# Taking the sums of an image pair one slot ahead of its normalisation

### Which function is being tuned?

```python
def _gn(v, G=32, eps=1e-05):          # mean and variance of a group of 8 channels
    ...
    return ((g - m) / jnp.sqrt(s + eps)).reshape(v.shape)

def _L0_conv_ref(x, conv1_w, conv1_b, mu, conv2_w, bn...):
    x = jnp.einsum('oc,bchw->bohw', conv1_w, x) + conv1_b[None, :, None, None]
    xf = x.reshape(b, c, n)
    x_t = xf.transpose(0, 2, 1)
    m = mu                            # 256 x 32 bases
    for _ in range(3):
        z = jax.nn.softmax(jnp.matmul(x_t, m), axis=2)
        z_ = z / (EPS + z.sum(axis=1, keepdims=True))
        m = _l2norm(jnp.matmul(xf, z_), axis=1)
    rec = jax.nn.relu(jnp.matmul(m, z.transpose(0, 2, 1))).reshape(b, c, h, w)
    return batch_norm(jnp.einsum('oc,bchw->bohw', conv2_w, rec))

def _L1_conv_ref(x, ...):
    g_x, theta_x, phi_x = ...         # three 1x1 convolutions, 256 to 128 channels
    f_div_C = jnp.einsum('bnc,bcm->bnm', theta_x, phi_x) / N
    y = jnp.einsum('bnm,bmc->bnc', f_div_C, g_x)
    return batch_norm(conv1x1(w_w, w_b, y)) + x

x = x + _L0_conv_ref(_gn(x), ...)
x = x + _L1_conv_ref(_gn(x), ...)
```

### What does the change do?

The eight sum passes of a pair leave the first half of its gn slot. They stand in the slot before, four of them between ScalarE's zt copy and norm_x1 of image a, the other four behind the last finish. In the gn slot the four norm_x passes take their place in the first half. TensorE's average, VectorE's group_x and affine_x move up with them, and SyncE's load of the next pair moves ahead of one store and of the four transposes. The sums of squares get a semaphore of their own. Slot -1 keeps its own sums for pair 0 and takes those of pair 1 at its end.

```diff
@@ -225,7 +225,8 @@
         vec_gn1 = steps("vec_gn1", GN_GROUP + ["gscale", "gshift"])
         pool_gn1 = steps("pool_gn1", ["rstd", "xl0", "xl1", "xl2", "xl3"])
         act_sum = steps("act_sum", [f"sum{k}" for k in range(PC)])
-        act_gn1 = steps("act_gn1", [f"sumsq{k}" for k in range(PC)] + [f"xs{k}" for k in range(PC)])
+        act_sq = steps("act_sq", [f"sumsq{k}" for k in range(PC)])
+        act_gn1 = steps("act_gn1", [f"xs{k}" for k in range(PC)])
         act_xh = steps("act_xh", [f"xh{k}" for k in range(PC)])
         pe_gn1 = steps("pe_gn1", ["avg"])
 
@@ -354,17 +355,17 @@
                     store(t * PAIR - 5, 1, 1)
                 if lp:
                     store(t * PAIR - 4, 0, 0)
+                if more:
+
+                    sp.wait_ge(*act_gn1(t + 1, "xs3"))
+                    if not exists(t):
+                        sp.wait_ge(*vec_w(0, "xs3"))
+                    load(t + 2)
+                if lp:
                     store(t * PAIR - 4, 0, 1)
                 if gn:
                     turn_x(t + 1, 0)
                     turn_x(t + 1, 1)
-                if more:
-
-                    sp.wait_ge(*act_gn1(t + 1, "xs3"))
-                    if not exists(t):
-
-                        sp.wait_ge(*vec_w(0, "xs3"))
-                    load(t + 2)
                 if em:
                     residual(t, 1, cv)
                 if lp:
@@ -493,8 +494,10 @@
 
                 if k:
                     act.wait_ge(*act_sum(g - 1, f"sum{k - 1}"))
-                elif exists(g - 2):
-                    act.wait_ge(*act_sum(g - 2, f"sum{PC - 1}"))
+                else:
+                    act.wait_ge(*pe_gn1(g - 1, "avg"))
+                    if exists(g - 2):
+                        act.wait_ge(*act_sum(g - 2, f"sum{PC - 1}"))
                 nc.scalar.activation(junk[:, 0, :], x[:, k, :], ACT.Identity,
                                      accum_out=sum1[:, k, 0:1]).then_inc(act_sum.sem, 1)
 
@@ -502,11 +505,11 @@
 
                 act.wait_ge(x_loaded[k // CT], (g + 1) * 16)
                 if k:
-                    act.wait_ge(*act_gn1(g, f"sumsq{k - 1}"))
+                    act.wait_ge(*act_sq(g, f"sumsq{k - 1}"))
                 elif exists(g - 1):
-                    act.wait_ge(*act_gn1(g - 1, f"sumsq{PC - 1}"))
+                    act.wait_ge(*act_sq(g - 1, f"sumsq{PC - 1}"))
                 nc.scalar.activation(junk[:, 1, :], x[:, k, :], ACT.Square,
-                                     accum_out=sum1[:, k, 1:2]).then_inc(act_gn1.sem, 1)
+                                     accum_out=sum1[:, k, 1:2]).then_inc(act_sq.sem, 1)
 
             def norm_x(g, k, n=N):
 
@@ -571,29 +574,24 @@
                 if cv and em:
                     rec_hi(a, 2)
                     rec_hi(a, 3)
-                if gn:
-                    if not first:
-                        sum_x(g, 0)
-                    sumsq_x(g, 0)
+                if first:
+                    for k in range(PC):
+                        sumsq_x(g, k)
                 if em:
                     exps(t, 1, act_em)
                 if gn and not first:
-                    sum_x(g, 1)
+                    norm_x(g, 0)
                 if em:
                     z_hi(t, 1, act_em)
                 if lp:
                     pg_hi(p, 0)
-                if gn:
-                    sumsq_x(g, 1)
-                    if not first:
-                        sum_x(g, 2)
-                    sumsq_x(g, 2)
+                if gn and not first:
+                    norm_x(g, 1)
+                    norm_x(g, 2)
                 if lp:
                     pg_hi(p, 1)
-                if gn:
-                    if not first:
-                        sum_x(g, 3)
-                    sumsq_x(g, 3)
+                if gn and not first:
+                    norm_x(g, 3)
                 if lp:
                     pg_hi(p, 2)
                 if em:
@@ -606,16 +604,11 @@
                     for k in range(PC):
                         norm_x(g, k, FIRST)
                         x_hi(g, k, FIRST)
-                if gn and not first:
-                    norm_x(g, 0)
                 if lp:
                     pg_hi(p, 3)
                 if lp and not cv:
                     finish(a - 2, 0, t - 2, 2)
                     finish(a - 2, 0, t - 2, 3, 2)
-                if gn and not first:
-                    norm_x(g, 1)
-                    norm_x(g, 2)
                 if cv:
                     rec_hi(b, 0)
                     rec_hi(b, 1)
@@ -633,7 +626,6 @@
                     rec_hi(b, 3)
                 if gn and not first:
                     x_hi(g, 1)
-                    norm_x(g, 3)
                     x_hi(g, 2)
                     x_hi(g, 3)
                 if em:
@@ -641,6 +633,10 @@
 
                         act.wait_ge(*pe_em(t, f"zt{i}"))
                         nc.scalar.activation(zt[:, i, :], ps[:, 4 + i, :].bitcast(F16), ACT.Copy).then_inc(act_em.sem, 1)
+                if t + 2 < B // PAIR:
+                    for k in range(2):
+                        sum_x(g + 1, k)
+                        sumsq_x(g + 1, k)
                 if cv:
                     for ct in range(CT):
                         norm_x1(a, 0, ct)
@@ -673,6 +669,10 @@
                     finish(p, 1, t - 2, 2)
                 if lp and not cv:
                     finish(p, 1, t - 2, 3, 2)
+                if t + 2 < B // PAIR:
+                    for k in range(2, PC):
+                        sum_x(g + 1, k)
+                        sumsq_x(g + 1, k)
                 if cv:
                     norm_x1(b, 1, 0)
 
@@ -1068,10 +1068,14 @@
                     rec_lo(a, 3)
                 if em:
                     normalise(t, 0)
+                if gn:
+                    group_x(g)
                 if cv:
                     add_x(a, 0, 0, t - 1)
                 if em:
                     next_bases(t, 0)
+                if gn:
+                    affine_x(g)
                 if second:
                     batch_norm_roots()
                 if cv:
@@ -1103,12 +1107,8 @@
                     square_u(t, 1)
                 if lp:
                     pg_lo(p, 1)
-                if gn:
-                    group_x(g)
                 if em:
                     normalise(t, 1)
-                if gn:
-                    affine_x(g)
                 if cv:
                     stats_x1(0, 1, 1)
                 if lp:
@@ -1395,7 +1395,7 @@
 
             def average_x(g):
 
-                pe.wait_ge(*act_gn1(g, "sumsq3"))
+                pe.wait_ge(*act_sq(g, "sumsq3"))
                 if exists(g - 1):
                     pe.wait_ge(*act_sum(g - 1, "sum3"))
                 else:
@@ -1514,6 +1514,8 @@
                     result(a - 2, 0, 0, act_out(q, "out3") if lq and em else None)
                 if em:
                     square_norms(t, 0)
+                if gn:
+                    average_x(g)
                 if cv and not em:
                     rebuild(a, 0, 2, None)
                     rebuild(a, 0, 3, None)
@@ -1546,8 +1548,6 @@
                     phi_g(p, 1, 2, None)
                 if em:
                     square_norms(t, 1)
-                if gn:
-                    average_x(g)
                 if cv:
                     conv2(a, 3, None)
                 if lp and cv:
```

More of the change, by code:

```diff
@@ L356, in slot @@
                     store(t * PAIR - 4, 0, 0)
-                    store(t * PAIR - 4, 0, 1)
-                if gn:
-                    turn_x(t + 1, 0)
-                    turn_x(t + 1, 1)
                 if more:
@@ L367, in slot @@
                     load(t + 2)
+                if lp:
+                    store(t * PAIR - 4, 0, 1)
+                if gn:
+                    turn_x(t + 1, 0)
+                    turn_x(t + 1, 1)
                 if em:
```

### What did one profiled run look like?

The page is one execution under the profiler, slowest core; times in us unless marked ns, Lnnn a source line. Parts: engine busy times, 40 slices in busy tenths (PEclk is TensorE's granted clock), DMA queues, the critical chain, the costliest instruction groups (busy, mean ns, idle before and its releaser), DMA issues. The chain is left out here.

```text
span 666.9 us, 19337 instructions
## 1 busy us (share of the span) xinstructions
PE 537.2 (81%) x8202; PEld 381.2 (57%) x8202; DVE 512.1 (77%) x1369; ACT 373.1 (56%) x564; POOL 158.3 (24%) x99
## 2 busy tenths in 40 slices
PE   0253657688999799989998898989997999889876
PEld 0143545366576567656766666666765676545543
DVE  5657758867878887888789788979788878867632
ACT  4415626652677567754885387637865433555242
POOL 0500500260205220431135021612052200221120
PEclk9976658797999999998999899999999999899889
DMA  6570290184018800790049303960185004211012
GB/s 262 91 227 1 41 276 3 65 132 186 2 37 182 258 3 1 203 301 6 3 160 217 132 2 105 176 229 2 23 228 132 2 2 159 74 54 64 31 65 95
DMA packets 80246, 70.63 MB, mean 106 GB/s; under 512 B 67616, under 2 KB 67616, under 8 KB 80032
## 3 DMA queue, kind: packets, MB, share of 16 engines
q1 hardware_dynamic: 80160, 69.39, 37.4%
HBM read 35.83 MB, written 16.78 MB: 79 GB/s over the span
## 5 line engine op out<-in xcount | busy, mean ns | idle before, releaser
L410 POOL TENSOR_TENSOR x_l<-x,x_h 128x1024 f16<-128x1024 f32 x32 | 68.9, 2155 | 87.6 <-ACT x_h L537 86.3
L428 POOL TENSOR_TENSOR x_l<-xs,x_h 128x1024 f16<-128x1024 f32 (+1 forms) x32 | 69.0, 2169 | 77.2 <-ACT x_h L524 77.2
L529 ACT ACTIVATE x<-x,gshift,gscale 128x1024 f32<-128x1024 f32 x32 | 39.6, 1238 | 53.8 <-DVE gshift L863 53.8
L997 DVE SCALAR_TENSOR_TENSOR pg_l<-ps,pg_h 128x512 f16<-128x512 f32 x64 | 43.7, 684 | 32.2 <-ACT pg_h L477 32.2
L477 ACT ACTIVATE pg_h<-ps 128x512 f16<-128x512 f32 x64 | 37.6, 597 | 50.1 <-PE ps L1232 50.1
L1226 PE MATMUL ps<-wpg_h,x_h 128*128 128x256 f16 x256 | 62.3, 282 | 0.0
L1226 PE MATMUL ps<-wpg_l,x_h 128*128 128x256 f16 x256 | 62.1, 281 | 0.0
L1226 PE MATMUL ps<-x_h,a_h 128*128 128x512 f16 x128 | 49.3, 385 | 6.0 <-DVE a_h L1020 5.9
L404 POOL TENSOR_TENSOR rstd<-gv,minus_half 128x2 f32<-128x2 f32 x16 | 11.1, 696 | 168.3 <-DVE gv L827 168.3
L1226 PE MATMUL ps<-mp_h,x_h 128*128 128x32 f16 x768 | 42.1, 179 | 10.5 <-ACT x_h L524 8.9
L1226 PEld LDWEIGHTS ps<-mp_h,x_h 128*128 128x128 f16 x768 | 40.5, 97 | 15.5 <-ACT x_h L524 9.0
(11 more groups left out here) (228 smaller groups left out, 1515.3 us busy)
## 6 DMA issues: line engine op xcount, KB each, us to landing
image<-x_dram SPq DMA_DIRECT2D x16, 1024.0 KB, 7.2
xres<-x_dram SPq DMA_DIRECT2D x16, 1024.0 KB, 8.1
out_dram<-pack SPq DMA_DIRECT2D x16, 512.0 KB, 6.5
out_dram<-ob SPq DMA_DIRECT2D x16, 512.0 KB, 5.2
pack<-pack_dram SPq DMA_DIRECT2D x1, 1280.0 KB, 11.7
pack<-pack_dram SPq DMA_DIRECT2D x1, 939.0 KB, 4.9
xt_h<-x_h SPq DMA_TRANSPOSE x16, 5.5
xt_l<-x_l SPq DMA_TRANSPOSE x16, 5.3
```

The lines of the kernel that those rows point to most:

```text
L410: nc.gpsimd.tensor_tensor(x1l[:, i, ct, :], x1[:, i, ct, :], x1h[:, i, ct, :], ALU.subtract).then_inc(pool_gn2.sem, 1)
L428: nc.gpsimd.tensor_tensor(xl[:, k, 0:n], xs[:, k, 0:n], xh[:, k, 0:n], ALU.subtract).then_inc(pool_gn1.sem, 1)
L529: nc.scalar.activation(x1[:, i, ct, :], x1[:, i, ct, :], ACT.Identity, bias=gshift2[:, ct:ct + 1], scale=gscale2[:, ct:ct + 1]).then_inc(a ...
L997: nc.vector.scalar_tensor_tensor(pl[:, 2 * j:2 * j + 2, :].rearrange("p t c -> p (t c)"), ps[:, 4 + j % 2, :], S_PHI / (S_XN * S_W), ph[:, ...
```

### What were the times without the change?

| what | value |
|---|---|
| time, median of 3 (lowest to highest) | 668.7 us (665.8 to 669.01) |
| the profiled execution, its span | 668.72 us, 666.9 us |
| TensorE matmul busy | 537.2 us, 81% |
| VectorE busy | 512.1 us, 77% |
| ScalarE busy | 373.1 us, 56% |
| GpSimd busy | 158.3 us, 24% |
| one sum or sum-of-squares pass on ScalarE (L498, L508) | median 1,050 and 1,052 ns, and a read of 194 ns that overlaps the next |
| one norm_x pass on ScalarE (L516) | mean 1,195 ns |
| the root on GpSimd for a pair (L420) | mean 1,010 ns |
| TensorE waiting for the average's sums (L1406 <- ACT) | 2.5 us in 5 times |
| VectorE waiting for that average, one slot (320 to 395 us) | 1.4 us |

### What happened to the run time?

Change in run time: +4.1%.

The changed kernel takes 695.0 us (median, 694.15 to 696.21) against 667.4 us before: 1.0406 times as long, 95% interval 1.0375 to 1.0436. Slower was forecast, but by about a third of this.

A forecast was written before the change was run, and what follows sets the result against it. TensorE was taken to bind the steady slots. Five slots of 2.7 us, less 0.5 for the average, give 11, plus 4 at the start, 15; somewhat over half was taken: 677 us, range 664 to 688.

The forecast's parts named there:

- TensorE binds in the steady slots: Steady slots: TensorE is busy 63.45 of 70 us, so a slot gains only a few microseconds and pays for added waits.
- The group statistics cost VectorE 0.8 us: First half of a slot: the statistics' small operations, ahead of the affine step, cost VectorE some 0.8 us.
- The affine step waits 2.4 us for GpSimd's late root: Behind a slot's first next_bases: VectorE stands still about 2.4 us for the root; rec_l and soft_shift come about 3.3 us late.
- About 2 us of it come back where the statistics stood: At the statistics' old place, with their 1.4 us wait, about 2 us return, leaving a net loss of 1.3 us a slot.
- Four passes ahead of norm_x1 hold phi_g back 1.4 us more: Second half: four passes of 1.05 us meet 2.78 us free on ScalarE; phi_g waits 1.4 us more, the other four fit.
- The average's wait goes, 0.5 us a slot: First half: TensorE's wait for the average, 0.5 us a slot in the trace, is saved.
- At the start the first exponential comes 4 us late: First slot: pair 1's sums wait for a load issued at about 24 us; the 31.69 us exponential comes about 4 us later.
- Somewhat over half of the 15 us sum: Whole kernel: of 15 us summed loss, somewhat over half is taken, since part goes under other waits.

### Why the prediction missed its size

The prediction said 677 us, 664 to 688, and slower; the kernel took 695.0 us for 667.4 before.

The main cause of the 27.6 us is that the change moves VectorE's group statistics and affine step into the time of GpSimd's two low-part passes (the subtractions that make the float16 low part of x, some 2.1 us each). While a pass runs, VectorE's small operations on SBUF alone are held: two of the statistics took 1.19 and 1.98 us for 0.16 and 0.17 before, and each ended as a pass ended. Behind this stall a wait for GpSimd's root was hidden, which comes after the same passes. With the statistics reading PSUM and the affine step moved behind soft_shift (VectorE's subtraction of the maximum ahead of the next exponential), so that neither was left, the kernel took 678.0 us: 17 of the 27.6 us went. Either of the two edits alone left 691.5 and 694.35 us.

The Trainium skill's page "SBUF — State Buffer", section "Who interferes with whom", states that VectorE and GpSimd share one pair of SBUF ports, that whoever issues first has it for its whole instruction while the other is blocked, and that VectorE contends for it with two SBUF inputs, if GpSimd's instruction reads SBUF, or in a 2-port mode, which tensor_scalar can enter. The traces agree: gsq has two SBUF inputs and the long gv is a tensor_scalar on SBUF, and with an operand in PSUM both took 0.16 us beside a running pass.

Point by point, where slots 2 to 6 are the five steady slots with a normalisation, each with three rounds of bases that run from an exponential over a logarithm to the next exponential, and ScalarE's mt copy behind the third round divides slot from slot:

- *TensorE binds in the steady slots, and a wait put in front of it is paid for.* Right. Its wait for the new bases (mp_h) rose from 1.5 to 19.3 us.
- *The group statistics cost VectorE 0.8 us ahead of the affine step.* This failed: they took 3.6 us (333.48 to 337.07 us) by the stall, which the prediction put at nothing. The trace before had the sign, an operation of the second normalisation that took 1.08 us beside a pass for 0.17 elsewhere.
- *The affine step waits 2.4 us for GpSimd's late root, so rec_l (the low part of the reconstruction) and soft_shift come 3.3 us late.* The delay was nearly right, 3.8 us from a slot's first logarithm to its next exponential (12.0 for 8.2), but its cause was not; the size came near because the stall and the wait both end with the passes. VectorE's wait for that root was 1.4 us in the whole run, all of it at the start. The stall came earlier, in the statistics, which ended as the passes did, so the root was there when the affine step came, and TensorE waited for the bases and not for rec_l. The named wait was real, but hidden: with the statistics on PSUM it appeared as 2.40 us, and the kernel took 691.5 us. Moving the affine step alone behind soft_shift left 694.35 us, and making the root first shifted the stall to the affine step's operations (1.77 and 2.04 us), with 696.4 us.
- *About 2 us of it come back where the statistics stood, net 1.3 us a slot.* This is the term that failed by most. From that exponential to the next, where the statistics and their 1.4 us wait had stood, the five slots together took 101.87 us for 103.30: 0.3 us a slot came back. The logarithm, the normalisation and the bases of a round need the exponential of that round, so what stands ahead of it shifts the whole round. The stretch from the first logarithm to the exponential cost 19.06 us in five slots, of the 20.35 that they lost.
- *Four passes ahead of norm_x1 hold phi_g back 1.4 us more.* Right in place. TensorE's wait ahead of phi_g, the second block's phi and g convolutions, rose from 7.6 to 13.9 us in six times, about 1 us each; the other four passes fitted, with 0.57 us left. From the second of these exponentials to the mt copy the five slots lost 7.22 us, and 4.50 came back from the mt copy to the next logarithm, so the net was 0.5 us a slot. With two of the passes moved ahead of ScalarE's zt copy this wait fell to 8.0 us, but the time, 692.3 us, not clearly; with the stall and the wait for the root removed as well, the kernel took 670.6 us.
- *The average's wait goes, 0.5 us a slot.* Right: TensorE's wait for ScalarE's sums is gone from its list.
- *At the start the first exponential comes 4 us late, because the sums of pair 1 wait for their load.* It came 0.8 us late, since the load had landed by 28.3 us. Yet 6.1 us were lost up to the mt copy of slot 0: the load now goes ahead of the first transposes, and TensorE waited 7.52 and 3.92 us for them. With the load put back behind the transposes alone this wait was gone; but ScalarE's sums then waited for the load, 93.8 us in seven times, and the kernel took 778.1 us, so how much of the 6.1 us the transposes cost stays open.
- *Somewhat over half of the 15 us sum, as part hides under other waits.* Wrong. In full, the sum would have given 684 us (668.7 and 15), and without the 2 us a slot that were to come back, 694. That this last figure is near the measured one is in part luck: phi_g's 1.4 us a slot were 0.5 net, the 3.3 us of delay were 3.8, and the 4 us of the start were 6.1.

SyncE's queue of the kernel before, and then after (start, time to issue, transfer), and TensorE's waits for these transposes after:

```profile
21.14 1.97 SPq L326 DMA_TRANSPOSE xt_h<-x_h  x1
26.00 1.77 SPq L326 DMA_TRANSPOSE xt_l<-x_l  x1
```

```profile
23.31 0.88 SPq L322 DMA_DIRECT2D image<-x_dram  x2
24.29 7.07 SPq L327 DMA_TRANSPOSE xt_h<-x_h  x1
31.46 3.05 SPq L327 DMA_TRANSPOSE xt_l<-x_l  x1
```

```profile
37.50 0.61 PE L1276 MATMUL ps<-zz,xt_l 128*128 128x32 f16 x16 [7.52 <-DMA xt_l<-x_l]
42.03 0.61 PE L1276 MATMUL ps<-zz,xt_l 128*128 128x32 f16 x16 [3.92 <-DMA xt_l<-x_l]
```

The first transpose, issued right behind the two loads, holds SyncE 7.07 us for 1.97 before, and the first low part follows at 31.46 us for 26.00. With the load put back it was 1.98 us, and the low part followed at 25.91.

### What carries over to other kernels?

Before a VectorE operation is moved, look at what GpSimd runs at its new place: an operation of 0.16 us with all operands in SBUF can last as long as GpSimd's pass, and it shows as busy, not as a wait; compare durations of one line between traces. With an operand in PSUM the same statistics took 0.16 us each beside a running pass. A wait that goes may uncover another behind it: the statistics on PSUM alone, the affine step moved alone and the root made first left 691 to 696 us, and only the first two together reached 678. And an operation put ahead of a serial round delays the whole round; don't count on its old place to give the time back.

### What was not expected of the hardware?

The stall can sit on either side of the root, and there VectorE paid: GpSimd's pair of passes took 4.34 us beside the held statistics, 4.21 to 4.22 us beside the held affine step, and 4.34 to 4.38 us in most other places. But GpSimd can lose time too: in the kernel before, one pair in a late slot took 4.89 us, beside a VectorE operation with both operands in SBUF that took 2.50 us for 0.69.

TensorE's granted clock fell after the idle time that the stall made. TensorE waited 3.52 us for the new bases, up to 337.92 us; busy time by window of the kernel after (PE, PEld, DVE, ACT, POOL, then clock, DMA share, GB/s):

```profile
334.00:337.50 3.50, 0.40 (x2) 0.00 (x0) 3.43 (x4) 1.82 (x3) 3.31 (x3) 1.00 0.00 0
337.50:340.80 3.30, 2.88 (x96) 2.61 (x97) 3.14 (x10) 0.00 (x0) 0.66 (x1) 0.75 0.03 5
340.80:343.00 2.20, 2.20 (x15) 0.86 (x12) 1.39 (x2) 0.50 (x2) 0.00 (x0) 0.60 0.00 0
343.00:346.00 3.00, 2.95 (x20) 1.73 (x18) 2.77 (x5) 1.66 (x3) 0.00 (x0) 1.00 0.00 0
```

The granted clock is 1.00 as the engine falls idle and 0.60 to 0.75 in the 5.5 us after the wait, so part of that time is at the lower of its two levels, 1.2 instead of 2.4 GHz. The second convolution's matmuls there start 0.43 us apart (341.23, 341.65, 342.08), before 0.215 us (391.30, 391.52, 391.73). With the statistics reading PSUM and the affine step behind soft_shift, slots 2 to 6 have 0.98 to 1.00, as before (0.97 to 1.00); in the changed kernel they have 0.89 to 0.98.
